# Expert layer of a vision tower: tiles of 64 rows as the stationary operand, in two column groups, instead of tiles of 128 rows as the moving operand

### What does this kernel compute?

```python
# tensor (592 rows, 256), W1 (16, 256, 1024), W2 (16, 1024, 256)
logits = jnp.einsum('bsd,de->bse', tensor, Wr) + br
probs = jax.nn.softmax(logits, axis=-1)
topv, topi = jax.lax.top_k(probs, 2)
gate = jnp.sum(jax.nn.one_hot(topi, 16, dtype=tensor.dtype) * topv[..., None], axis=-2)
h = jax.nn.relu(jnp.einsum('bsd,edh->bseh', tensor, W1) + b1)
y = jnp.einsum('bseh,ehm->bsem', h, W2) + b2
out = jnp.einsum('bse,bsem->bsm', gate, y)
```

### Which lines change?

The expert tiles have 64 rows and an expert's slots begin at multiples of 64. The turned rows (128 x 64) are now the stationary operand of the up product and W1 is the moving one, in pieces of 256 columns. With 64 stationary columns a product fills half of the array's columns. So there are two column groups: the first writes inner units 0 to 511 to PSUM partitions 0 to 63, the second units 512 to 1023 to partitions 64 to 127. The inner rows are therefore copied to SBUF (a quarter by ScalarE, a quarter by VectorE, each for both groups), turned block by block on TensorE, and get bias and relu on the way out of PSUM. In the down product the turned inner units are stationary, and the groups share out the 256 outputs, 128 each. The outputs of a tile leave in two transfers of 64 x 128. There is one buffer for the rows of a tile where there were two. The loops over experts are unrolled, the weight transfers go through GpSimd's queue once an expert's last down product is done, and the count of tiles is summed before it is multiplied.

```diff
@@ -41,12 +41,12 @@
 HIDDEN = 1024
 HB = HIDDEN // P
 PAIRS = 2 * TOKENS
-TILES = EXPERTS + (PAIRS - EXPERTS) // P
-AHEAD = 1
-SLOTS = (TILES + AHEAD + 1) * P
+MT = 64
+TILES = EXPERTS + (PAIRS - EXPERTS) // MT
+SLOTS = (TILES + 2) * MT
 ROWS = [P, P, P, P, TOKENS - 4 * P]
 RT = len(ROWS)
-LIMITS = (TOKENS - 1) // P + 1
...
         kheads = wexp[:, 1:4, :].rearrange("p u c -> p (u c)")[:, 0:HEADS * TOKENS].rearrange(
             "p (m e n) -> p m e n", m=DB, e=HPB)
-        hid = keym[:, 0:HB * P].rearrange("p (m n) -> p m n", m=HB)
+        up = late[:, 0:HIDDEN // 2]
+        upT = late[:, HIDDEN // 2:HIDDEN].rearrange("p (m n) -> p m n", m=HB)
...
-        over = sb("over", [EXPERTS, LIMITS], BF16)
+        over = sb("over", [EXPERTS, LIMITS])
+        tiles = sb("tiles", [EXPERTS, 1], BF16)
...
-        xs = sb("xs", [P, AHEAD + 1, D])
-        ysb = sb("ysb", [P, D])
-        zeros = ysb[:, :]
+        xs = sb("xs", [MT, D])
+        xT = sb("xT", [P, DB, MT])
+        ysb = sb("ysb", [P, P])
+        zeros = sb("zeros", [P, D])
...
-        xs_bank, up_bank_a, up_bank_b, y_bank = bank[2], bank[3], bank[0], bank[6]
+        xs_bank, y_bank, up_banks, turn_banks = bank[2], bank[6], bank[3:5], (bank[0], bank[1], bank[5], bank[7])
...
-            return (eng.value_load(starts[0:1, bass.ds(e, 1)], min_val=0, max_val=TILES - 1),
-                    eng.value_load(starts[0:1, bass.ds(e + 1, 1)], min_val=1, max_val=TILES))
+            return (eng.value_load(starts[0:1, e:e + 1], min_val=e, max_val=TILES - EXPERTS + e),
+                    eng.value_load(starts[0:1, e + 1:e + 2], min_val=e + 1, max_val=TILES - EXPERTS + e + 1))
...
+            def load_rows(i):
+                sp.dma_start(xs[:, :], slot_rows[bass.ds(i * MT, MT), :]).then_inc(xs_in, 16)
+
+            def store_rows(i):
+                for g in range(2):
+                    sp.dma_start(slot_rows[bass.ds(i * MT, MT), g * P:(g + 1) * P], ysb[g * MT:(g + 1) * MT, :]
+                                 ).then_inc(y_out, 16)
 
             sp.wait_ge(scattered, 2 * RT * 16)
-            for j in range(AHEAD):
-                sp.dma_start(xs[:, j, :], slot_rows[j * P:(j + 1) * P, :]).then_inc(xs_first[j], 16)
-            sp.dma_start(xs[:, AHEAD, :], slot_rows[AHEAD * P:(AHEAD + 1) * P, :]).then_inc(xs_in, 16)
+            load_rows(0)
+            sp.wait_ge(xs_turned, 1)
+            load_rows(1)
...
-            def expert(e, u, following):
-
-                first, end = tiles_of(sp, e)
-                with sp.Fori(first, end) as j:
-                    sp.wait_ge(xs_turned, j + (AHEAD + 1))
-                    sp.dma_start(xs[:, AHEAD, :], slot_rows[bass.ds((j + (AHEAD + 1)) * P, P), :]).then_inc(xs_in, 16)
-                    sp.wait_ge(y_ready, j + 1)
-                    sp.dma_start(slot_rows[bass.ds(j * P, P), :], ysb[:, :]).then_inc(y_out, 16)
-                if following is not None:
-                    sp.dma_start(wexp[:, u, :], experts[bass.ds(following, 1)].rearrange("o p c -> (o p) c")
-                                 ).then_inc(w_in[u], 16)
-                return end
-
-            with sp.Fori(0, EXPERTS // RING - 1) as g:
-                for u in range(RING):
-                    expert(g * RING + u, u, g * RING + (RING + u))
-            for u in range(RING):
-                end = expert(EXPERTS - RING + u, u, None)
-            sp.wait_ge(xs_in, end * 16 + 16)
+            _, total = tiles_of(sp, EXPERTS - 1)
+            with sp.Fori(0, total) as i:
+                sp.wait_ge(xs_turned, i + 2)
+                load_rows(i + 2)
+                sp.wait_ge(y_ready, i + 2)
+                store_rows(i)
+            sp.wait_ge(xs_in, total * 16 + 32)
...
             pool.wait_ge(slots_ready, 2)
-            _, end = tiles_of(pool, EXPERTS - 1)
-            pool.wait_ge(y_out, end * 16 + 16)
+            for e in range(EXPERTS):
+                _, end = tiles_of(pool, e)
+                if e + RING < EXPERTS:
+                    pool.wait_ge(down, end)
+                    pool.sem_inc(slot_free, 1)
+                    pool.wait_ge(slot_free, e + 1)
+                    nc.gpsimd.dma_start(wexp[:, e % RING, :], experts[e + RING]).then_inc(w_next[e % RING], 16)
+            pool.wait_ge(y_out, end * 32 + 16)
...
-            def every(k):
-
-                return over[:, k:k + 1].to_broadcast([EXPERTS, P])
-
-            for k in range(LIMITS):
-                mm = nc.tensor.matmul(b, every(k), slots16b[:, :], start=False, stop=k == LIMITS - 1)
-            mm.then_inc(v_full, 1)
-
-            linear(("starts",), fill(("starts",))[:, 0:EXPERTS + 1], [every(k) for k in range(LIMITS)],
-                   [tri16b[:, :]] * LIMITS)
+            every = tiles[:, 0:1].to_broadcast([EXPERTS, P])
+            nc.tensor.matmul(b, every, slots16b[:, :], start=False, stop=True).then_inc(v_full, 1)
+
+            linear(("starts",), fill(("starts",))[:, 0:EXPERTS + 1], [every], [tri16b[:, :]])
...
-            def turn(rows, j):
-
+            def turn(i):
+
+                pe.wait_ge(xs_in, i * 16 + 16)
+                pe.sem_inc(xs_seen, 1)
                 for k in range(DB):
-                    mm = nc.tensor.transpose(xs_bank[:, k * P:(k + 1) * P], rows[:, k * P:(k + 1) * P], ident)
+                    mm = nc.tensor.transpose(xs_bank[:, k * MT:(k + 1) * MT], xs[:, k * P:(k + 1) * P],
+                                             ident[0:MT, 0:MT])
                 mm.then_inc(xs_turned, 1)
 
-            for j in range(AHEAD):
-                pe.wait_ge(xs_first[j], 16)
-                if j:
-                    pe.wait_ge(xs_copied, j)
-                turn(xs[:, j, :], j)
+            half, quarter, blocks = HIDDEN // 2, HIDDEN // 4, HB // 2
+
+            def expand(i, w1, q):
+
+                for k in range(DB):
+                    for g in range(2):
+                        mm = nc.tensor.matmul(up_banks[q][g * MT:(g + 1) * MT, 0:quarter], xT[:, k, :],
+                                              w1[:, k, g * half + q * quarter:g * half + (q + 1) * quarter],
+                                              start=k == 0, stop=k == DB - 1)
+                mm.then_inc(up_done, 1)
+
+            def turn_up(i, q):
+
+                pe.wait_ge(up_copied[q], i + 1)
+                for b in range(2 * q, 2 * q + 2):
+                    nc.tensor.transpose(turn_banks[b][:, 0:P], up[:, b * P:(b + 1) * P], ident
+                                        ).then_inc(up_turned, 1)
+
+            def contract(i, w2):
+
+                for b in range(blocks):
+                    pe.wait_ge(relued[b], i + 1)
+                    for m in (b, blocks + b):
+                        for g in range(2):
+                            mm = nc.tensor.matmul(y_bank[g * MT:(g + 1) * MT, 0:P], upT[:, m, :],
+                                                  w2[:, m, g * P:(g + 1) * P], start=m == 0, stop=m == HB - 1)
+                mm.then_inc(down, 1)
+
+            turn(0)
             pe.wait_ge(slots_ready, 2)
-            with pe.Fori(0, EXPERTS // RING) as g:
-                for u in range(RING):
-                    w1 = wexp[:, u, 0:DB * HIDDEN].rearrange("p (k n) -> p k n", k=DB)
-                    w2 = wexp[:, u, DB * HIDDEN:DB * HIDDEN + HB * D].rearrange("p (m n) -> p m n", m=HB)
-                    first, end = tiles_of(pe, g * RING + u)
-                    with pe.Fori(first, end) as j:
-                        pe.wait_ge(w_in[u], g * 16 + 16)
-
-
-                        pe.wait_ge(xs_copied, j + 1)
-                        for up_bank, full, m0 in ((up_bank_a, up_a, 0), (up_bank_b, up_b, 4)):
-                            for i in range(4):
-                                m = m0 + i
-                                for k in range(DB):
-                                    mm = nc.tensor.matmul(
-                                        up_bank[:, i * P:(i + 1) * P], w1[:, k, m * P:(m + 1) * P],
-                                        xsT[:, bass.ds(j, 1), k, :].rearrange("p j n -> p (j n)"),
-                                        start=k == 0, stop=k == DB - 1)
-                            mm.then_inc(full, 1)
-                        pe.wait_ge(xs_in, j * 16 + 16)
-                        pe.wait_ge(xs_copied, j + AHEAD)
-                        turn(xs[:, AHEAD, :], j)
-
-                        pe.wait_ge(relu_a, j + 1)
-                        for m in range(HB):
-                            if m == HB // 2:
-                                pe.wait_ge(relu_b, j + 1)
-                            mm = nc.tensor.matmul(y_bank[:, 0:D], hid[:, m, :], w2[:, m, :],
-                                                  start=m == 0, stop=m == HB - 1)
-                        mm.then_inc(down, 1)
+            for e in range(EXPERTS):
+                w1 = wexp[:, e % RING, 0:DB * HIDDEN].rearrange("p (k n) -> p k n", k=DB)
```

(135 more changed lines are left out.)

### Where does the old version spend its time?

How to read it: one execution, slowest core, us unless ns; L and a number is a source line. 1 busy time by engine, 2 the same in 40 slices (tenths; PEclk the granted TensorE clock), 3 DMA queues, 4 the chain that set the end, 5 groups by cost and what they waited for, 6 DMA issues and landing times.

```text
span 379.5 us, 5979 instructions
## 1 busy us (share of the span) xinstructions
PE 333.6 (88%) x1929; PEld 269.9 (71%) x1930; DVE 141.8 (37%) x332; ACT 114.9 (30%) x309; POOL 58.9 (16%) x67
## 2 busy tenths in 40 slices
PE   5999899999999999999954499999999999999700
PEld 3766677666666777777833499989999999899600
DVE  0204967988747652434162012111311211131122
ACT  1013276977742331443240021122122212211100
POOL 0000215344440020410027000000000000000072
PEclk9999998999999999999865589999999999999955
DMA  7993000000189600000002118887438846850142
GB/s 256 386 422 128 0 0 3 1 2 2 35 360 405 242 2 0 0 2 0 0 19 102 37 43 307 328 329 272 138 152 282 306 187 248 304 223 28 41 105 87
DMA packets 17196, 54.85 MB, mean 145 GB/s; under 512 B 1900, under 2 KB 12762, under 8 KB 14874
## 3 DMA queue, kind: packets, MB, share of 16 engines
q1 hardware_dynamic: 16218, 52.20, 37.5%
q0 software_dynamic: 960, 2.43, 2.2%
HBM read 46.77 MB, written 7.85 MB: 144 GB/s over the span
## 4 chain that ended last, share of the span: by engine, by line
PE 74%; DMA 7%; DVE 6%; POOL 5%; issue 4%; ACT 1%; SPq 0%; POOLq 0%; ACTq 0%; DVEq 0%
PE bank L484 21%; PE bank L850 17%; PE bank L863 15%; PE bank L598 4%; DMA xs<-slot_rows 4%; PE bank L636 3%; DVE rstd L1040 3%; PE bank L622 2%; POOL spec L450 2%; PE bank L714 2%; POOL slot_rows L439 2%; PE bank L527 2%; PE bank L595 2%; PE bank L827 2%; DMA spec<-in_spec_c 1%
## 5 line engine op out<-in xcount | busy, mean ns | idle before, releaser
L850 PEld LDWEIGHTS bank<-late,wexp 128*128 128x128 f32 x608 | 73.4, 198 | 4.3 <-issue 3.5
L850 PE MATMUL bank<-late,wexp 128*128 x608 | 74.3, 282 | 2.0 <-issue 1.7
L863 PE MATMUL bank<-wexp,keym 128*128 128x256 f32 x304 | 68.7, 379 | 0.0
L1304 DVE TENSOR_SCALAR keym<-bank,wexp 128x128 f32<-128x128 f32 x76 | 21.4, 344 | 114.6 <-PE bank L850 114.6
L863 PEld LDWEIGHTS bank<-wexp,keym 128*128 128x128 f32 x304 | 56.3, 190 | 6.9
L1005 ACT ACTIVATE keym<-bank,wexp 128x128 f32<-128x128 f32 x76 | 21.7, 369 | 48.0 <-PE bank L850 48.0
L450 POOL DMA_INDIRECT spec<-slot_rows,slot x10 | 9.5, 945 | 155.2 <-POOLq L446 152.4
L1010 ACT ACTIVATE ysb<-bank 128x256 f32<-128x256 f32 x19 | 7.3, 384 | 85.9 <-PE bank L863 85.9
L414 POOL TENSOR_TENSOR patchm<-patchm,rden 111x444 f32<-111x444 f32 (+1 forms) x24 | 20.2, 843 | 23.7 <-DVE rden L1124 23.6
L598 PE MATMUL bank<-wexp,cen 128*111 128x444 f32 (+1 forms) x48 | 21.0, 518 | 0.0
L1040 DVE RECIPROCAL rstd<-std 128x296 f32<-128x296 f32 x8 | 16.0, 2000 | 8.2 <-ACT std L884 8.2
(11 more groups left out here) (164 smaller groups left out, 444.8 us busy)
## 6 DMA issues: line engine op xcount, KB each, us to landing
wexp<-in_experts SPq DMA_DIRECT2D x16, 2052.0 KB, 9.0
slot_rows<-ysb SPq DMA_DIRECT2D x1, 3456.0 KB, 27.5
xs<-slot_rows SPq DMA_DIRECT2D x21, 128.0 KB, 5.8
slot_rows<-ysb SPq DMA_DIRECT2D x19, 128.0 KB, 2.3
patchm<-in_patches SPq DMA_DIRECT2D x2, 888.0 KB, 9.4
late<-in_inproj_w SPq DMA_DIRECT2D x1, 1024.0 KB
late<-in_conv_w SPq DMA_DIRECT2D x1, 1024.0 KB
spec<-in_spec_c SPq DMA_DIRECT2D x3, 256.0 KB, 4.4
```

The costliest lines, as they stand in the source:

```text
L850: mm = nc.tensor.matmul(up_bank[:, i * P:(i + 1) * P], w1[:, k, m * P:(m + 1) * P], xsT[:, bass.ds(j, 1), k, :].rearrange("p j n -> p (j n)"),
L863: mm = nc.tensor.matmul(y_bank[:, 0:D], hid[:, m, :], w2[:, m, :], start=m == 0, stop=m == HB - 1)
L1304: r = nc.vector.tensor_scalar(hid[:, 4 + i, :], up_bank_b[:, i * P:(i + 1) * P], b1[:, 4 + i:5 + i], 0.0, ALU.add, ALU.max)
```

### How long did it take before?

| | before |
|---|---|
| time, median of 3 runs | 383.63 us (383.63 to 384.78) |
| span of the profiled execution | 379.5 us |
| TensorE busy | 333.6 us (88%) |
| TensorE weight loads | 269.9 us (71%) |
| VectorE busy | 141.8 us (37%) |
| ScalarE busy | 114.9 us (30%) |
| GpSimd busy | 58.9 us (16%) |
| TensorE on L850, the up product | 74.3 us, 608 instructions |
| TensorE on L863, the down product | 68.7 us, 304 instructions |
| memory traffic over the span | 46.77 MB read, 7.85 MB written |

### What did the forecast say?

TensorE was taken to bound the expert stage: 27 tiles of 4.9 us (4.1 at the least, 0.4 incomplete overlap, 0.4 waits) make 132 us, 11 less than 143, giving 373 us, range 350 to 402.

### Faster or slower?

The edit cost 11.1% of the run time.

The changed kernel takes 427.13 us (median of 4 runs, 422.3 to 431.85) against 383.63 us, a ratio of 1.111 with a 95% interval of 1.102 to 1.120. It is slower by about 43 us. The likeliest case was forecast as 373 us and the range ended at 402 us. Some runs of a kernel lie over 1.5% above its fastest, in a slower state (here the one of 431.85 us); the ratios and the differences between kernels leave such runs out, and the changed kernel then counts as 426.1 us.

What follows compares the result with a forecast made beforehand.

Steps and rivals of the forecast that it cites:

- The likeliest case: Whole kernel: 373 us, from 27 tiles of 4.9 us in the expert stage; chance of faster 0.6.
- The number of tiles: Expert stage: 74 pairs per expert, half an unfilled tile each, 18.5 + 8 = 26.5, say 27 tiles (25 to 29).
- The column groups overlap: Up and down products on TensorE: with full overlap 1.75 + 1.75 us per tile, in turn 3.5 + 3.5.
- the strongest rival: Expert products: float32 column groups do not run side by side; 7.6 us a tile, 205 us, 445 us; no separate chance given.
- A tile without disturbance: Expert stage: 4.1 us per tile at the least, 4.9 with 0.4 for incomplete overlap and 0.4 for waits.
- 0.6 of turns: TensorE, per tile: four block turns and two half-size row turns add 0.22 + 0.22 + 0.15 = 0.6 us.
- overlap that is not full: Up and down products: 0.4 us per tile, for twice as many weight loads per streamed column.
- the allowance for waits: Expert tile: 0.4 us for the second quarter's copy before its turn and the row buffer's round.
- the round of the one row buffer: Row loads: 5.8 us at the median, queued behind the weights; must fit in one tile.
- 2.3 us for a store: Output stores of the expert stage: 2.3 us for a store ahead of the weights.
- The weights should keep up: Weight transfers of the expert stage: 9.0 us each with four slots, expected to keep up.
- The milder rival: Expert stage: tile of 5.6 us, bound by row buffer or weight loads; 151 us, 392 in all; no separate chance given.

### Why was the prediction wrong?

**What makes the changed kernel slower.** It cuts the time of a tile from 7.5 to 4.7 us and has one buffer for the rows and one for the outputs, while the transfers into and out of them take up to 8 and 10 us when a 2 MB weight refill is under way. At nine of the 27 tiles VectorE and TensorE then wait until about the refill's end. With the twelve refills left out (later experts use stale weights) the changed kernel took 377.6 us instead of 426 to 427. With the refills kept, but an output buffer per tile and no row load after the first (the output is that of other rows), it took 379.5 us. So 47 to 49 us, more than the whole loss of about 43, come from these two waits. The buffers themselves were no fewer: of the two row buffers of before, one held the first tile's rows only, and the loop over the tiles used the other alone.

**The number of tiles was right.** 27 tiles of 64 rows were forecast, from 74 pairs per expert and half a tile unfilled, and 27 came, where 19 of 128 rows had been.

**The column groups overlap, as forecast.** In turn they would have cost 3.5 us of up and 3.5 of down per tile; the strongest rival rested on that and gave 445 us. The chain of waits shows 1.73 and 1.94 us. Up is at the full factor of two, down a little under it (3.46 / 1.94 = 1.8), with a weight load of 64 columns for every 128 streamed. The Trainium skill says that products placed in different column groups of the array run at the same time (TensorE: Matmul & The Clock Gate, "Part 3: Packing small matmuls"); this trace agrees, with 1.73 us for what 3.57 us did before.

**A tile without disturbance came out near the forecast, in part by luck.** 4.9 us were forecast: 3.5 of products, 0.6 of turns, 0.4 for overlap that is not full, 0.4 of waits. Without refills a tile takes 4.65 us. The products are 3.66 us, so the overlap lacked 0.2 and not 0.4; the turns are 1.01 us (0.37 + 0.27 + 0.37), 0.4 more than at the price of before. The changes of expert and a first tile at half the clock, about 0.5 us per tile, had no term of their own; they took the place of the 0.4 of waits. The stage lasts 138.9 us, or 5.1 per tile, where 132 us were forecast. With both waits taken away and the refills kept, the kernel with 64-row tiles takes 0.986 of the time before (0.978 to 0.995), though it then leaves out the row loads.

**The step that failed is the allowance for waits: 0.4 us a tile, 11 us in all.** The refills and the waits behind them cost 1.8 us a tile, 48 us in all (187.0 against 138.9 us of stage). The prediction named the round of the one row buffer, quoted its 5.8 us and said that it "must fit in one tile", but took no further step. In the kernel before, a row load took, from issue to landing:

```profile
...
DMA to landing us min/median/max: 1.9/5.9/7.3
...
```

That fitted between the middles of two tiles of 7.5 us, and cannot fit in 4.7. The prediction also took 2.3 us for a store, measured where the stores went ahead of the refills, and did not see that VectorE's wait for the store stands in front of the copy of the second quarter, so that a late store stops TensorE too. "The weights should keep up" was true: TensorE never waited for them. They did harm as traffic, not as late data. The milder rival had a part of this cause, a tile bound by the row buffer, but its 392 us was 35 us short: it had 5.6 us per tile, and the stage came to 6.9.

**The waits cost more than their length.** TensorE was idle for 29.6 us more than in the kernel without refills. The other 18.4 us were its clock: after a stall it ran at half the clock for some microseconds, and the same 1,458 products took 149.8 us at a mean of 0.86 instead of 131.4 us at 0.98. It is the waits that do this, not the refills: with the refills kept and both waits gone the mean clock was 0.98 again. The prediction had no term for this; the trace of before could not show it, since TensorE was busy for 142.6 of 144 us there.

**What was ruled out.** An output buffer for every tile alone gave 413.7 us, 12 of the 47 to 49, and no row load after the first alone 427.2 us, nothing: the waits for the two transfers end at about the same moment, and whichever is left keeps most of the loss. Refills back on SyncE's queue behind the stores, as before the change, gave 429.6 us: the wait for the stores vanished and that for the rows grew from 33.2 to 43.0 us. So neither the new queue nor the earlier start of the refills is the cause.

**How a refill holds up a store.** The transfer records of the trace show it. From 255 to 258 us, with a refill on GpSimd's queue (q0) and stores on SyncE's (q1) under way, the two queues moved (queue, packets, MB, share of the engines' time):

```profile
...
q0 software_dynamic: 56, 0.92, 80.2%
q1 hardware_dynamic: 54, 0.03, 3.0%
...
```

One record of a refill (a row of 16,416 bytes, 0.61 us at the median) goes with one of a store (512 bytes, 0.03 us). The records do not say on which engine they ran, so the turns are read from their counts: by half microsecond from 255.5 us, 8 of the one and 8 of the other ended, then 11 and 11, 10 and 10, 14 and 14, 7 and 7. A refill has 128 such records and the two stores of a tile have 128 too, so they run out together: in this stretch the last refill row ended at 261.42 us and the last store row at 261.47. The row load was issued at 255.36 us on the stores' queue, and its first row moved at 260.69. The Trainium skill states that each transfer engine alternates between the queues a packet at a time, and drains a whole packet of about 9 to 17 descriptors from one before it switches (DMA: Bandwidth & Descriptors, "Queues, rings and completion order"). The trace agrees on the turns and not on their size: by these counts they are of one record. Refills cut into eight pieces, with records of 0.17 us, fit this for the stores: VectorE's wait for them fell from 54.8 to 14.7 us and the time to 414.7 us.

**What stays open** is why the row loads still took up to 8.1 us beside the refill in pieces. A second row buffer, which would keep the output right, stores of fewer and longer rows, and a way to let the small transfers ahead altogether were not tried.

### What carries over to other kernels?

Where a change shortens the period of a loop, set every round trip that must fit in one period against the new period, with its longest landing and not its median, and count the buffers: a transfer that took 6 to 7 us under a period of 7.5 was free and is not under 4.7. Ask also which engine, working in order, stands at the far end of a late transfer: here VectorE waits for a store, and the copy that TensorE needs next stands behind that wait. Where two waits end together, removing one can show nothing (427.2 us with the row loads gone), so take away both, or what delays them, before a cause is dismissed.

### What did the runs show of the hardware?

- Two float32 products in two column groups of 64 run side by side: 16 instructions of 256 columns in 1.73 us, 0.108 us each, where before one of 256 columns took 0.216 us in a chain (3.46 / 16).
- Between two queues with work, the transfer engines took turns one record at a time: 56 of 16,416 bytes (0.61 us each) beside 54 of 512 bytes (0.03 us) in 3 us. With 128 records each, the refill and the two stores of a tile ended within 0.05 us of each other.
- A refill of 2 MB holds up small transfers on its own queue and on another alike. Stores of 32 KB took 1.8 us at the least and up to 9.9 us beside a refill on GpSimd's queue; row loads of 64 KB took up to 8.2 us there and up to 8.3 us behind a refill on their own queue. Refills took 8.5 to 10.4 us.
- A stretch in which TensorE was busy for 1.57 of 4 us was followed by a granted clock of 0.50, the lower of its two levels. Over the stage, such stretches cost 18.4 us beside 29.6 us of waiting.
